# Step 0 of a cross-attention starts with its keys and values, its queries follow, and weights and biases move

### Which function is being tuned?

```python
def layernorm(x): return (x - mean(x)) / sqrt(var(x) + 1e-5)

def cross_attention(query, key, value, mask, Wq, bq, Wk, bk, Wv, bv, Wo, bo):   # 16 heads of 32
    Q, K, V = query @ Wq.T + bq, key @ Wk.T + bk, value @ Wv.T + bv
    scores = einsum('bhqd,bhkd->bhqk', Q, K) / sqrt(32)
    scores = where(mask == 0, -inf, scores)
    attn = einsum('bhqk,bhkd->bhqd', softmax(scores), V)
    return attn @ Wo.T + bo

def circular_mixing(x, Wq, bq, Wk, bk, Wv, bv):
    q, k, v = x @ Wq + bq, x @ Wk + bk, x @ Wv + bv
    s = sum(bind(k, v), axis=1)      # bind: irfft(rfft(k) * rfft(v))
    return unbind(s, q)              # irfft(rfft(s) * conj(rfft(q)))

def ffn(x, W1, W2, Wg, bg):          # 8 experts, each token to the one of its largest logit
    e = argmax(x @ Wg + bg)
    return gelu(x @ W1[e]) @ W2[e]

x = x + cross_attention(layernorm(x), ctx, ctx, mask, ...)   # x 32x32x512, ctx 32x257x512, float32
x = x + circular_mixing(layernorm(x), ...)
x = x + ffn(layernorm(x), ...)
```

### What does the change do?

Weights and context of step 0 are loaded and split in four chunks, keys and values of step 0 are projected first (TensorE runs 11 matmuls on constant data ahead of them), and the queries come behind, the last ones between step 0's scores. The last row's values are computed in four column groups of one bank. The output weights are loaded and split in two halves during steps 12 and 14, the loads of the mixing weights are issued behind the token transposes and, the third, in a later step. The product of value bias and output weights is dropped: the value bias goes into two rows of the last block of values, with a constant in the same rows of the probabilities, so that the attention adds it.

```diff
-        TR_BANKS = (BE, BF, BG, BH)
+        TR_BANKS = (BF, BG, BH, BE)
+        FIRST_PROJ = (BA, BB, BE, BC, BD, BA, BB, BC)
+        Q_BANKS = (BA, BB, BA, BB, BA, BB, BA, BG)
...
-        wq_stage, wk_stage = ctx_stage
-        wv_stage, wo_stage = wt_stage[2], view(p_off, [KC, D], F32)
+        wk_stage, wv_stage = ctx_stage[1], wt_stage[2]
+        wq = [view(a_at[2] + n * W_HALF, [KC, D], F16) for n in range(2)]
+        wq_stage = view(p_off, [KC, D], F32)
+        wo_stage = wt_sum
...
+            for k in range(KC):
+                sp.dma_start(wk_stage[:, k], i["wk_t"][:, k]).then_inc(s[f"first_landed{k}"], 16)
+                sp.dma_start(ctx_stage[0][:, k], i["ctx_t"][0][:, k]).then_inc(s[f"first_landed{k}"], 16)
+            sp.dma_start(wv_stage, i["wv_t"]).then_inc(s["wv_landed"], 16)
             sp.dma_start(x_tok[:, 0:2], i["x_t"][:, 0:2]).then_inc(s["x_landed0"], 16)
             sp.dma_start(x_tok[:, 2:HT], i["x_t"][:, 2:HT]).then_inc(s["x_landed1"], 16)
             sp.dma_start(ident, i["ident"]).then_inc(s["ident_landed"], 16)
...
+            sp.dma_start(wq_stage, i["wq_t"]).then_inc(s["wq_landed"], 16)
+            sp.dma_start(x_tok[:, HT:NT], i["x_t"][:, HT:NT]).then_inc(s["x_landed2"], 16)
             sp.dma_start(ctxl_stage, i["ctx_last"]).then_inc(s["ctxl_landed"], 16)
...
+            sp.wait_ge(s["first_lo"], 2 * KC - 1)
             sp.dma_start(ctx_stage[1], i["ctx_t"][1]).then_inc(s["ctx_landed1"], 16)
-            sp.wait_ge(s["tr_ps"], NT)
-            sp.wait_ge(s["w_lo"], 3)
-            for n in range(3):
-                sp.dma_start(wt_stage[n], i["awt"][n].rearrange("p k c d -> p (k c) d")).then_inc(s[f"wt_landed{n}"], 16)
-            for src, dst in ((i["slot_iota"], slot_iota), (i["tri16"], tri16), (i["ones16"], ones16),
-                             (i["wg"], wg_stage), (i["bg"].partition_broadcast(P), bg_bc),
-                             (i["rank_order"], rank_order), (i["tok_ids"], tok_ids), (i["id_offset"], id_offset),
-                             (i["quarter_offset"], quarter_offset)):
-                sp.dma_start(dst, src).then_inc(s["gate_landed"], 16)
-
-            sp.wait_ge(s["last_lo"], 2)
+            sp.wait_ge(s["split_lo"], 1)
+            sp.dma_start(ctx_stage[0], i["ctx_t"][2]).then_inc(s["ctx_landed0"], 16)
...
+            sp.wait_ge(s["last_lo"], 1)
             for n in range(2):
-                sp.dma_start(i["vlast_dram"][n], vlast[n]).then_inc(s["vlast_stored"], 16)
-            sp.wait_ge(s["vlast_stored"], 32)
+                for c in range(KC):
+                    sp.dma_start(i["vlast_dram"][n][:, c * P:(c + 1) * P], vlast[n][c * B:(c + 1) * B]
+                                 ).then_inc(s["vlast_stored"], 16)
+            sp.wait_ge(s["vlast_stored"], 2 * KC * 16)
             for rows, n in ((0, 0), (PAIRS, 0), (2 * PAIRS, 1), (3 * PAIRS, 1)):
                 sp.dma_start(vl_all[rows:rows + PAIRS],
                              i["vlast_dram"][n].rearrange("(t b) (c x) -> (b c) t x", b=PB, c=KC)
                              ).then_inc(s["vl_landed"], 16)
+            def load_mixing(n):
+
+                sp.dma_start(wt_stage[n], i["awt"][n].rearrange("p k c d -> p (k c) d")).then_inc(s[f"wt_landed{n}"], 16)
+
+            sp.wait_ge(s["tr_ps"], NT)
+            load_mixing(0)
+            load_mixing(1)
...
+                if m == 1:
+                    sp.wait_ge(s["q_ps"], 2 * KC)
+                    load_mixing(2)
+                    for src, dst in ((i["slot_iota"], slot_iota), (i["tri16"], tri16), (i["ones16"], ones16),
+                                     (i["wg"], wg_stage), (i["bg"].partition_broadcast(P), bg_bc),
+                                     (i["rank_order"], rank_order), (i["tok_ids"], tok_ids),
+                                     (i["id_offset"], id_offset), (i["quarter_offset"], quarter_offset)):
+                        sp.dma_start(dst, src).then_inc(s["gate_landed"], 16)
+                if m in OUT_STEPS:
+                    n = OUT_STEPS.index(m)
+                    sp.wait_ge(s["w_lo"], 2 + n)
+                    sp.wait_ge(s["wt_lo"], 6)
+                    sp.dma_start(wo_stage, i["wo_t"][:, 2 * n:2 * n + 2]).then_inc(s[f"wo_landed{n}"], 16)
...
+            def last_block_constants():
+
+                pool.wait_ge(s["w_lo"], 2)
+                for b in range(PB):
+                    g.memset(p_rows[b][:, 2 * KC * LM:], 0.0).then_inc(s["last_zero"], 1)
+                pool.wait_ge(s["last_zero"], 3)
+                for b in range(PB):
+                    at = 2 * KC * LM + B
+                    g.memset(p_rows[b][:, at:at + B + 1:B], SP_).then_inc(s["last_zero"], 1)
+                pool.wait_ge(s["last_zero"], 5)
...
+            for n in range(KC):
+                query_hi(n)
+            pool.wait_ge(s["q_hi"], KC)
+            pool.wait_ge(s["last_lo"], 2)
             queries_of(0)
-            step(0)
+            query_hi(KC)
+            query_hi(KC + 1)
+            last_block_constants()
+            pool.wait_ge(s["bv_lo"], 1)
+            last_values(0)
+            query_hi(KC + 2)
+            last_keys(0, 0)
+            query_hi(KC + 3)
+            last_keys(0, 1)
+            queries_of(1)
...
+            def first_step():
+                for k in range(KC):
+                    act.wait_ge(s[f"first_landed{k}"], 32)
+                    hi(wk[0][:, k], wk_stage[:, k], SW).then_inc(s["first_hi"], 1)
+                    hi(ctx_hl[0][0][:, k], ctx_stage[0][:, k], SX).then_inc(s["first_hi" if k < KC - 1 else "split_hi"], 1)
+                weight_hi(wv, wv_stage, "wv_landed")
+                for c in range(KC):
+                    k_first(c)
+                act.wait_ge(s["w_lo"], 1)
+                weight_hi(wq, wq_stage, "wq_landed")
+                v_first(0)
+                v_first(1)
+                act.wait_ge(s["ctxl_landed"], 16)
+                hi(ctxl[0], ctxl_stage, SX).then_inc(s["ctxl_split"], 1)
+                tokens_hi(lnT_tile, 0, 0)
+                v_first(2)
+                v_first(3)
+                act.wait_ge(s["ctx_landed1"], 16)
+                hi(ctx_hl[1][0], ctx_stage[1], SX).then_inc(s["split_hi"], 1)
+                act.wait_ge(s["last_zero"], 1)
+                act.wait_ge(s["consts_landed"], 16 * (7 + HC))
+                for rows in (B, 2 * B):
+                    hi(vl_cur[rows:rows + 1].rearrange("p (b c) x -> p b c x", b=PB),
+                       bv_stage[rows:rows + 1].unsqueeze(1).broadcast_to((1, PB, KC, P)), SX).then_inc(s["bv_hi"], 1)
+                act.wait_ge(s["bq_done"], 1)
+                query(0)
+                act.wait_ge(s["ab_split"], 1)
+                hi(ab[0], ab_sd, SW).then_inc(s["ab_split"], 1)
+                query(1)
+                query(2)
+                act.wait_ge(s["last_ps"], 1)
+                hi(vlast[0], BD[:, 0:P], 1.0 / SW).then_inc(s["last_hi"], 1)
+                act.wait_ge(s["last_ps"], 2)
+                hi(klast[0], BC[:, 0:KC * B].rearrange("p (c b) -> p c b", c=KC), SK / (SX * SW)).then_inc(s["last_hi"], 1)
+                tokens_hi(lnT_tile, 0, 1)
+                query(3)
+                query(4)
+                query(5)
+                exp(0, 0)
+                query(6)
+                p_hi(0, 0)
+                exp(0, 1)
+                query(7)
+
+            first_step()
...
+                if st - 2 in OUT_STEPS:
+                    n = OUT_STEPS.index(st - 2)
+                    act.wait_ge(s[f"wo_landed{n}"], 16)
+                    hi(wo[0][:, 2 * n:2 * n + 2], wo_stage, SW).then_inc(s["w_hi"], 1)
...
+            def first_step():
+                v.memset(fill, 1.0).then_inc(s["fill_ready"], 1)
+                for k in range(KC):
+                    dve.wait_ge(s["first_hi"], 2 * k + 1)
+                    lo(wk[1][:, k], wk_stage[:, k], SW, wk[0][:, k]).then_inc(s["first_lo"], 1)
+                    if k < KC - 1:
+                        dve.wait_ge(s["first_hi"], 2 * k + 2)
+                    else:
+                        dve.wait_ge(s["split_hi"], 1)
+                    lo(ctx_hl[0][1][:, k], ctx_stage[0][:, k], SX, ctx_hl[0][0][:, k]
+                       ).then_inc(s["first_lo" if k < KC - 1 else "split_lo"], 1)
+                weight_lo(0, wv, wv_stage)
+                for c in range(KC):
+                    k_first(c)
+                dve.wait_ge(s["consts_landed"], 16 * (7 + HC))
+                v.tensor_scalar(bq_scaled, bq_col, SX, None, ALU.mult).then_inc(s["bq_done"], 1)
+                k_bias = [kT[n][:, :, :, L] for n in range(2)]
+                bk_all = bk_col.unsqueeze(2).broadcast_to((P, KC, PB))
+                v.tensor_scalar(k_bias[0], bk_all, SK, None, ALU.mult).then_inc(s["chain_dve"], 1)
+                dve.wait_ge(s["chain_dve"], next(chain))
+                token_stats(0)
+                lo(k_bias[1], bk_all, SK, k_bias[0]).then_inc(s["k_bias_done"], 1)
```

(206 more changed lines are left out.)

217 lines of the change are left out of this document (58 added, 159 removed).

### Where does the old version spend its time?

How to read it: one execution, slowest core, us unless ns; L and a number is a source line. 1 busy time by engine, 2 the same in 40 slices (tenths; PEclk the granted TensorE clock), 3 DMA queues, 4 the chain that set the end, 5 groups by cost and what they waited for, 6 DMA issues and landing times.

```text
span 815.2 us, 22075 instructions
## 1 busy us (share of the span) xinstructions
PE 778.0 (95%) x8816; PEld 463.4 (57%) x8816; DVE 626.1 (77%) x984; ACT 468.6 (57%) x838; POOL 244.6 (30%) x411
## 2 busy tenths in 40 slices
PE   4999999999999999999999999996899999999995
PEld 2544455554455554455556544555867866876883
DVE  6857888888887887777668668787787878879770
ACT  2726655657665666654548034237468768756960
POOL 1421444333444333444231200013054332232220
PEclk9999999999999999999999999996899999999998
DMA  9353233443234443233522511103899998998610
GB/s 335 142 188 79 58 93 92 107 106 62 75 86 98 106 107 73 61 89 96 121 55 55 208 52 52 51 1 114 291 370 412 399 345 287 371 345 290 241 32 14
DMA packets 93744, 125.54 MB, mean 154 GB/s; under 512 B 76030, under 2 KB 78910, under 8 KB 82416
## 3 DMA queue, kind: packets, MB, share of 16 engines
q1 hardware_dynamic: 91104, 117.65, 45.2%
q0 software_dynamic: 2576, 7.02, 2.4%
HBM read 100.47 MB, written 6.88 MB: 132 GB/s over the span
## 4 chain that ended last, share of the span: by engine, by line
PE 84%; DVE 9%; ACT 3%; DMA 2%; issue 1%; POOL 0%; POOLq 0%; DVEq 0%; ACTq 0%
PE bank L1368 62%; PE bank L1702 10%; PE bank L1481 4%; PE bank L1674 3%; PE bank L1494 2%; ACT arena L705 2%; DVE arena L1004 2%; DVE arena L856 2%; DVE arena L1010 1%; PE bank L1381 1%; DMA arena<-arena 1%; ACT arena L622 1%; PE bank L1661 1%; DVE arena L1026 1%; DMA arena<-in_x_t 1%
## 5 line engine op out<-in xcount | busy, mean ns | idle before, releaser
L1368 PE MATMUL bank<-arena 128*128 128x160 f16 (+8 forms) x4064 | 588.6, 305 | 8.9 <-DVE arena L856 2.9
L1368 PEld LDWEIGHTS bank<-arena 128*128 128x128 f16 (+3 forms) x4064 | 334.9, 100 | 251.1 <-issue 14.5
L622 ACT ACTIVATE arena<-arena 128x256 f16<-128x256 f32 (+4 forms) x293 | 251.0, 905 | 19.9 <-PE bank L1674 9.0
L856 DVE SCALAR_TENSOR_TENSOR arena<-arena 128x2048 f16<-128x2048 f32 (+2 forms) x95 | 199.5, 2119 | 28.5 <-ACT arena L622 23.4
L622 ACT ACTIVATE arena<-bank 128x512 f16<-128x512 f32 (+1 forms) x175 | 101.2, 586 | 155.6 <-PE bank L1368 124.2
L856 DVE SCALAR_TENSOR_TENSOR arena<-bank,arena 128x512 f16<-128x512 f32 (+1 forms) x174 | 117.7, 685 | 58.1 <-ACT arena L622 54.3
L1702 PE MATMUL bank<-arena 128*128 128x512 f16 x384 | 86.6, 379 | 0.0
L705 ACT ACTIVATE arena<-arena 128x257 f32<-128x257 f32 x128 | 63.6, 499 | 27.0 <-DVE arena L1012 27.0
L504 POOL TENSOR_TENSOR arena<-arena 32x1024 f16<-32x1024 f32 (+1 forms) x16 | 33.0, 2064 | 149.0 <-PE bank L1481 145.4
L1702 PEld LDWEIGHTS bank<-arena 128*128 128x128 f16 x384 | 36.2, 98 | 41.1
L521 POOL COPY arena<-arena 32x256 f16 (+1 forms) x128 | 50.7, 396 | 24.0 <-DVE arena L856 11.8
(11 more groups left out here) (102 smaller groups left out, 456.6 us busy)
## 6 DMA issues: line engine op xcount, KB each, us to landing
arena<-in_w SPq DMA_DIRECT2D x64, 1024.0 KB, 7.9
arena<-in_ctx_t SPq DMA_DIRECT2D x16, 1024.0 KB, 5.3
arena<-in_awt SPq DMA_DIRECT2D x3, 1024.0 KB, 7.1
l_dram<-arena SPq DMA_DIRECT2D x4, 512.0 KB, 3.6
x_dram<-arena SPq DMA_DIRECT2D x1, 2048.0 KB, 13.2
arena<-in_x_t SPq DMA_DIRECT2D x2, 512.0 KB, 4.5
arena<-in_wq_t SPq DMA_DIRECT2D x1, 1024.0 KB, 6.7
arena<-in_x_t SPq DMA_DIRECT2D x1, 1024.0 KB, 9.0
```

Source lines behind the costliest of these rows:

```text
L622: return a.activation(dst, src, ACT.Copy, scale=scale)
L856: return v.scalar_tensor_tensor(dst, src, scale, h, ALU.mult, ALU.subtract)
L1368: last = m.matmul(out_ap, w, x, start=(n == 0), stop=(n == len(pairs) - 1))
```

### What were the times without the change?

| | |
|---|---|
| time, median of 3 runs | 812.46 us (812.34 to 813.0) |
| profiled execution | 817.21 us, its span 815.2 us |
| granted TensorE clock, mean over the span | 0.984 |
| busy: TensorE / VectorE / ScalarE / GpSimd | 778.0 / 626.1 / 468.6 / 244.6 us |
| HBM | 132 GB/s over the span |

### What happened to the run time?

About level: a run takes 0.2% less time than it did.

The changed kernel takes 810.84 us (median of 20 runs, 809.71 to 812.24) where the kernel before takes 812.49 us (20 runs beside it): a ratio of 0.998 with a 95% interval of 0.9974 to 0.9986. It is faster by 0.2%, 1.65 us, where 9 us were forecast. The profiled execution of the kernel before was 4.7 us above the median of its runs, and from 615 us on, among the experts, its trace shows seven waits of TensorE (0.17 to 0.42 us each) that the profile puts down to nothing but its own issue, where the trace after has one (0.65 us, at 610 us); so the two spans (815.2 and 808.3 us) are not compared, only their stretches up to 560 us.

A forecast was written before the change was run, and what follows sets the result against it. TensorE was taken as the limit in the opening and on to the experts. Savings of 2.7, perhaps 1 and 7 to 8 us, less 2 to 3 of waits, gave 9 us, all reaching the end: 803.5 us, range 800.5 to 808.5.

The forecast's parts named there:

- The opening: Work ahead of step 1, bound by TensorE: step 1 should begin near 61 us instead of 69.70, 9 us earlier.
- new waits for VectorE: In the opening, VectorE's order of splits and statistics delays tokens, queries and transposes: 2 to 3 us counted against the gain.
- most of the last-value product: In the opening, most of the 32-column-wide last-value group on TensorE is removed: a saving of perhaps 1 us.
- The saving passes to the end: From step 1 to the experts TensorE is the limit, so the opening's 9 us should reach the end.
- The strongest way to the other side: Step 1's attention waits over 10 us for step 0's probabilities, time 815 us; chance of any slower result 0.05.
- The clock at the start: In the opening, fillers let keys begin near 6 us, high clock soon after: part of a 7 to 8 us gain.
- The split output weights in the two late steps: Cost ScalarE and VectorE some 1 us in two late steps, inside VectorE's slack, so nothing in time.

### Why was the prediction wrong?

**The opening: right.** The prediction said that with keys and values first TensorE starts useful work near 6 us instead of 10, that the bias product and most of the last-value product disappear, that new waits for VectorE cost 2 to 3 us, and that step 1 begins near 61 us, 9 us earlier. Measured: keys at 6.43 us, step 1 at 60.48 us instead of 69.70, so 9.2 us earlier. The waits in the opening behind the start of the keys are 4.2 us (0.5, 1.6, 0.3, 1.5 and 0.3 us) where the kernel before had 2.4 (0.78 and 1.66 us), so 1.8 us are new. The last-value product went from 2.7 to 0.85 us, a saving of 1.9 us where 1 was counted. One reading in that sum was wrong: it put the scores of the old opening at 3.4 us, and they are two blocks of 0.85 us, 1.7 us in all. TensorE's opening before was 12.4 us idle and some 3.8 us slow, 16 us together and not 12.5; this did not move the forecast, whose terms were added up without it.

**The saving passes to the end: wrong, and this is the step that failed.** The prediction read from the steady steps (TensorE 38.34 of 40 us busy, VectorE 32.32) that TensorE is the limit from step 1 on, and let all 9 us through. Of them 8.5 us were left at step 1's attention and 2.8 us behind it. The main cause: the change leaves too little work of TensorE to cover step 0's softmax. From the start of the second half of the scores, the chain of reading them, maxima, exponentials, low parts, transpose and landing takes 20.2 us, and TensorE has 16.1 us of work and small waits ahead of the attention that needs the result. The transposed probabilities landed at 76.9 us, and from 72.7 us on TensorE's program order had nothing else ahead of them: it idled 4.16 us and then ran slowly for 3.1 us.

**What sets the length of the chain** is the order of VectorE's work. It waits for the first half's exponentials and splits a query group before it reads the second half of the scores, which had been ready for 2.8 us; later a query group and a key group stand ahead of the last probabilities. That order is no product of the change: in the kernel before, value groups stood in the same places, and the scores lay ready for 3.1 us. It cost nothing there because the chain was covered. With VectorE's order alone changed, so that it takes ready scores and ready probabilities first, the chain was 15.7 us (about 1 us of the difference is the transpose, which landed in 4.5 us instead of 5.5), the wait vanished, the third step's attention came 5.7 us earlier, and the kernel took 804.59 us, inside the forecast range of 800.5 to 808.5 and 1.1 us above the forecast of 803.5. With the first part of that reordering only (ready scores first, the last probabilities still behind the key group) the kernel took 809.83 us and waited 3.54 us.

**What the trace of before would have told.** A busy share says nothing of the latency that is hidden. In the kernel before, step 0's second half of scores started at 61.90 us, and the second half of the attention that needs its softmax at about 81.2 us: 19.3 us of TensorE's time covered the chain. The chain's own length stood in the trace, too: the last low parts of the probabilities ended at 75.93 us and the transpose landed 4.4 us after its issue at 75.96 us, so 18.5 us in all, 0.8 us short of a wait. The change takes out of that gap one group of twelve matmuls (2.6 us) and about half of 1.66 us of waiting: from 56.66 to 72.7 us there are 16.1 us. At the old chain's 18.5 us this is a wait of 2.4 us with VectorE's order as it had been. The chain also got 1.7 us longer. About 1.1 us of that is the transpose, which took 5.5 us to land instead of 4.4. Some 0.6 us lie ahead of it: the last four low parts took 2.43 us on VectorE instead of 1.66, while GpSimd was at work beside them and had been idle there before; whether GpSimd is the reason was not tested.

**The wait costs more than itself.** During the 4.16 us of idling the granted clock stayed at 1.00 up to its last microsecond, then went to 0.50 and stayed there for 3.1 us, so that the second half of the attention took 1.71 us instead of 1.07 and the scores 1.50 instead of 0.85: 1.3 us more. With sixteen constant matmuls in the wait both went at full speed (1.07 and 0.85 us), though the time fell by only 0.56 us, to 810.28 us, which is not clear of the noise. The Trainium skill, "TensorE: Matmul & The Clock Gate", section "HAM oscillation — how this bites in real kernels", has the same pattern: a wait for a DMA lets the clock fall, and the next burst starts at the lower level; the trace agrees, with 0.50 granted behind the wait of 4.16 us. The price varies: behind a wait of 3.54 us, in the kernel with the first part of the reordering only, it was 2.5 us up to the end of the products behind the scores, where it is 1.4 us here.

**The strongest way to the other side: right in place, wrong in size and cause.** The prediction named step 1's attention waiting for the probabilities, because the softmax shares its engines with eight queries and the transposes queue behind 2 MB of mixing loads, with a wait of over 10 us and a time of 815 us. The wait came at that place, with 4.16 us. Sharing with the queries is not what made it: up to the last low parts the chain took 14.6 us beside queries and 14.0 us beside values. The mixing loads are refuted, too: they had landed by about 58.6 us, 7 us before the first transpose was issued, and with them issued behind the transposes the wait was 4.07 us and the time 810.81 us. Nor was it TensorE's order of scores and queries: with both halves of the scores together ahead of the last queries the wait was 4.03 us and the time 810.88 us. The prediction set the case beside its sum as a remote one, and made no sum of the chain against what covers it.

**Smaller terms.** The clock at the start was counted within 7 to 8 us of gain. With the eleven constant matmuls left out, one traced execution lost 2.0 us up to step 1, but the median of ten (811.10 us) stands only 0.26 us above the changed kernel's; that term is not settled. The same page of the Trainium skill says, in its section "What's actually happening", that the number of slow matmuls at a kernel's start varies from run to run of one kernel. The traces bear out that much: the same eleven constant matmuls at the start took 4.27 us in one and 4.88 us in another. The split output weights in the two late steps cost nothing that the traces show: the lead is 2.8 us before and behind them.

**What stays open.** The traces' lead of 2.8 us at 557 us stands against 1.65 us in the medians; the 1.1 us between were not located. Why the second transpose of step 0 lands late was not found either. It took 4.4 us in the kernel before and 4.5 with VectorE fully reordered, but 5.3 to 5.6 us in each of the traces with VectorE's order as in the change, and 6.1 us with the first part of the reordering. Neither the mixing loads (5.4 us with them moved away) nor the idling of TensorE (5.3 us with matmuls in the wait) explains it. Whether a longer cover on TensorE, in place of a shorter chain, would also remove the wait was not run.

### What carries over to other kernels?

When a change shortens TensorE's work between a producer of scores and the consumer of their softmax, price the whole chain (reading, maxima, exponentials, low parts, transpose and its landing) against the work that is left to cover it, and not by busy shares: 19.3 us had covered 18.5, and 16.1 us could not. An order of work that costs nothing while it is hidden can become the limit without being touched. On the engine in the middle of such a chain, work that is ready and has a waiting consumer goes ahead of work that merely comes next: one reordering on VectorE was worth 6.2 us, more than three times the whole change before it. A stretch of 4 us in which TensorE idles is to be counted with the slow clock behind it, here 1.4 to 2.5 us more.

### What did the runs show of the hardware?

The landing of the same DMA transpose between two SBUF buffers is not steady: over a whole execution the median is 4.4 us from issue and the longest 6.2 us, in the kernel before as in the changed one. Where it falls on a transpose that TensorE is waiting for, it adds to the wait: 5.5 us to land in the changed kernel, 6.1 us with VectorE reordered in part, and 6.2 us in the step behind the wait that was filled with constant matmuls.

In the changed kernel the granted clock fell to 0.50 just before a wait of 4.16 us ended, and what followed ran slowly for 3.1 us. With VectorE reordered in part it fell some 1.1 us before a wait of 3.54 us ended, and the slow stretch went on into the next products (24 of them took 6.61 us instead of 5.35). With sixteen constant matmuls in the wait the granted clock stayed at 1.00.

At the start of a kernel the profile's granted clock reads 1.00 although matmuls of 512 columns take 0.45 to 0.47 us each instead of 0.22 us: there the level is read from the durations, not from the clock column. With the eleven constant matmuls at the start left out, four first key matmuls took 1.87 us and the next eight 3.62 us, and the stretch reads (the same columns as in the stretches above, the clock third from the end):

```profile
6.00:10.00 4.00, 3.47 (x9) 1.26 (x10) 1.80 (x3) 1.54 (x3) 0.00 (x0) 1.00 0.93 304
```
